# Second attention: for four units of nine the 16-bit probabilities come from a VectorE copy of the 32-bit exp

## The chip, the cores and the metric

The kernel runs on the 8 cores of one Trainium2 chip. Every core runs the same program on its own data, with no exchange between cores: two cores share one of four sequences of 1024 tokens, and each computes half of the last layer's rows. A core has TensorE (matmuls, into PSUM), VectorE, ScalarE (activation functions), GpSimd (which works on SBUF alone) and a queue of DMAs that SyncE issues. In the rows they are PE (PEld: its weight loads), DVE, ACT, POOL and SP. Each engine takes its instructions in the order in which the program lists them, and waits at a semaphore where one is named. The metric is the device time of the slowest core, in microseconds.

## The reference

A layer of four parts on x of 4 x 1024 x 128: a first attention, a feed-forward part with experts, a second attention, and the feed-forward part again. The change lies in the second attention (16 heads of 64, two extra "null" keys per head, a causal mask, a linear bias):

```
xn = (x - mu) * rsqrt(var + LN_EPS) * norm_g + norm_b
q = l2norm(xn @ Wq) * q_scale ; k = l2norm([null_k, x @ Wk]) * k_scale ; v = [null_v, x @ Wv]
sim = einsum('bhid,bhjd->bhij', q, k) * 8.0 + slopes * bias     # causal: -max above the diagonal
attn = softmax(sim)
out = einsum('bhij,bhjd->bhid', attn, v) ... @ Wout
x = x + out
```

## The kernel before

The second attention goes through its 16 heads in two passes of 8 (`hf` 0 and 1), each with a projection (`project_b`) and an attention (`attend_b`). The scores of one head, on and below the diagonal, are 36 blocks of 128 keys x 128 queries; four blocks make a *unit* of 128x512, and a head has nine (u = 0 to 8). For each unit:

- TensorE computes the scores into one of two PSUM tiles, `b_psS` (L1562, L1563, and the mask L1566). The row maximum is already subtracted there: it goes in as rows of `qb`.
- ScalarE takes exp of that tile twice: once rounded to 16 bits into `hi`, once in 32 bits into `full` (L1668). Both are rings of six units.
- `lo = full - hi`, in 16 bits, is made by GpSimd for units 0, 1, 5 and 7 (`LO_POOL`, L1724) and by VectorE for units 2, 3, 4, 6, 8 (`LO_DVE`, L1745).
- TensorE adds hi x v1, hi x v2 and lo x v1 into `b_psO` (L1597 to L1599), three units behind the scores (`LAG`).

Beside this runs the row maximum of the coming heads. TensorE computes their scores once more into `b_psM`, in six tiles (L1223, L1225); VectorE takes the maxima (L1253) and joins them with those of the null keys (L1262, into `nm`). GpSimd then makes, in eight small operations (L1704 to L1715, the function `maximum`), the parts of the maximum and of the null probabilities in `turn`; in between ScalarE takes the exp of the null scores (L1658). TensorE transposes `turn` (L1212), VectorE copies the result to `turned` (L1246), and a DMA stores it into `qb` for the next head's scores. Where this stands in the order of units is fixed by two tables: of head n+2 the tiles 0, 1, 2 go with units 6, 7, 8 (`EARLY`); of head n+1 the tiles 3 and 4 go with unit 0, tile 5 (with L1262) with unit 1, and the transpose and the copy with unit 5 (`LATE`). On VectorE the division of the finished output stands ahead of units 2 and 5 (L1271, L1273).

The order on each engine is that of the code; nothing is rearranged. GpSimd's loop for one head is: subtractions of units 0 and 1, then `maximum` of the next head, then the subtractions of units 5 and 7. ScalarE's null exp stands behind the exps of unit 2. VectorE's cast L1487 and its neighbours, of which rows are shown, belong to the projection ahead of the attention.

After the second pass `out_b` multiplies by Wout. There SyncE loads the experts' weights `tw1` and `tw2` for the last part into the memory of `qa` and `ka` (L1815), once all exps are done.

Of the kernel before, what the change touches and what calls it, by code (L numbers as in the profile page):

```python
# [711 lines left out]
def attend_a(nc, t, d):  # L712
# [46 lines left out]
    with ExitStack() as c:  # L759
# [226 lines left out]
        def _(pe):  # L986
# [143 lines left out]
RING = 6  # L1130
# [11 lines left out]
          "nm_ready nm_chain pool_chain lo_dve lo_pool pv_done o_ready o_inverted o_done turned_out out_copied "  # L1142
          "out_ready out_added v_ones").split()

# [358 lines left out]
def attend_b(nc, block, t, hf, last_out):  # L1503
# [14 lines left out]
    def unit(n, u):  # L1518
        return n * UNITS + u

    def use(n, k):
        return n * USES + k
# [14 lines left out]
    def _(pe):  # L1537
# [5 lines left out]
        def scores(n, par, u):  # L1543
# [11 lines left out]
            if unit(n, u) >= 2:  # L1555

                pe.wait_ge(s["exp_done"], unit(n, u) * 2 - 2)
            S = psS[(par + u) % 2]
# [10 lines left out]
        def values(n, par, u):  # L1569
# [16 lines left out]

            pe.wait_ge(s["exp_done"], unit(n, u) * 2 + 2)
            if u in LO_POOL:
                pe.wait_ge(s["lo_pool"], n * len(LO_POOL) + LO_POOL.index(u) + 1)
            else:  # L1590
                pe.wait_ge(s["lo_dve"], n * len(LO_DVE) + LO_DVE.index(u) + 1)
# [60 lines left out]
    def _(act):  # L1652
# [7 lines left out]
        def head(n, par):  # L1660
            for u in range(UNITS):

                act.wait_ge(s["s_ready"], unit(n, u) + 1)
                if unit(n, u) >= RING:
                    act.wait_ge(s["pv_done"], unit(n, u) - RING + 1)
                r = (3 * par + u) % RING
                for to in (hi, full):
                    a.activation(to[:, r, :], psS[(par + u) % 2][:], ACT.Exp).then_inc(s["exp_done"], 1)  # L1668
                if u == 2 and n < HALF - 1:
                    exp_null(n + 1)  # L1670
# [15 lines left out]
    def _(pool):  # L1686
# [31 lines left out]
        def head(n, par):  # L1718
            for i, u in enumerate(LO_POOL):
                if i == len(LO_POOL) // 2 and n < HALF - 1:  # L1720
                    maximum(n + 1)
                pool.wait_ge(s["exp_done"], unit(n, u) * 2 + 2)
                r = (3 * par + u) % RING
# [7 lines left out]
    def _(dve):  # L1731
        v = nc.vector

        def head(n, par):
            for u in range(UNITS):
# [4 lines left out]
                if u == 5:  # L1740
                    divide_b(nc, t, dve, hf, n, 0)
                if u not in LO_POOL:
                    dve.wait_ge(s["exp_done"], unit(n, u) * 2 + 2)
                    r = (3 * par + u) % RING
                    v.tensor_tensor(lo[:, r, :], full[:, r, :], hi[:, r, :], ALU.subtract).then_inc(s["lo_dve"], 1)  # L1745
# [57 lines left out]
def out_b(nc, block, t, d, out):  # L1803
# [7 lines left out]
    def _(sp):  # L1811

        sp.wait_ge(s["exp_done"], 2 * HALF * UNITS)
        for n in ("tw1", "tw2"):
# [3 lines left out]
    def _(pe):  # L1818

        pe.wait_ge(s["exp_done"], 2 * HALF * UNITS)  # L1820
        pe.wait_ge(s["use_done"], HALF * USES)
# [288 lines left out]
```

## Time and profile before

| | |
|---|---|
| median of 3 runs | 708.36 us (706.45 to 709.34) |
| span of the profiled execution, slowest core | 705.3 us (cores: 701.8 to 705.3); the profile gives no other time of it |
| busy, PE / DVE / ACT / POOL | 553.5 / 485.9 / 411.7 / 292.1 us |
| first pass of the attention | from about 387 to 490 us |
| second pass | from about 557 to 662 us |

The span runs from a core's first to its last instruction, and the median lies 3.1 us above it. Matmuls are pipelined and their records overlap, so a busy TensorE is not a TensorE at its peak. "Idle before" is idle time of the engine just ahead of an instruction, with the instruction whose end it waited for; idle time of an engine that others don't wait for costs nothing.

### The profile page before, as it was taken

Reading aid. Unit: us, or ns where it says so; the run is one execution under the profiler, and the core shown is the slowest. Engines: PE = TensorE matmul, PEld = TensorE weight load, DVE = VectorE, ACT = ScalarE, POOL = GpSimd, SP = SyncE. Lnnn points to the kernel's source line nnn. Section 1 sums busy time; section 2 is a strip of 40 time slices with the busy share of each in tenths; the row PEclk is TensorE's granted clock in tenths of the full one; section 3 lists DMA queues with packets and bytes.
Section 4 is the critical chain, followed back from the end, with each engine's and each line's share of the span. In section 5 each row is a group of like instructions: output and inputs, shape, how many; then the busy total and the mean of one; then the engine's idle time right before and its main releaser. Section 6 shows DMA issues by size and latency. Waiting matters only on the chain. (4 is left out here: it accounts for less than half of the span.)

```text
span 705.3 us, 14332 instructions; the slowest of 8 cores (701.8 to 705.3 us)
## 1 busy us (share of the span) xinstructions
PE 553.5 (78%) x5534; PEld 321.2 (46%) x5534; DVE 485.9 (69%) x878; ACT 411.7 (58%) x790; POOL 292.1 (41%) x413
## 2 busy tenths in 40 slices
PE   4231099999999987796866889988867889989976
PEld 3000012222222222464433777777335777878854
DVE  5571088888888700575997788785997478777375
ACT  4100067777777784344782677678684467677741
POOL 1100133554445442150762565564672255564253
PEclk9555579999999999787995999999995999999998
DMA  2596550100110003302245000000155000000430
GB/s 61 166 154 99 101 157 7 32 2 1 62 62 1 7 2 128 111 1 57 47 84 102 2 3 3 2 4 18 39 105 105 1 3 3 3 3 4 133 108 15
DMA packets 29621, 35.20 MB, mean 50 GB/s; under 512 B 6047, under 2 KB 23593, under 8 KB 28801
## 3 DMA queue, kind: packets, MB, share of 16 engines
q1 hardware_dynamic: 29555, 34.29, 21.0%
q8 instruction: 45, 0.74, 0.4%
q14 instruction: 21, 0.17, 0.1%
HBM read 24.91 MB, written 1.84 MB: 38 GB/s over the span
## 5 line engine op out<-in xcount | busy, mean ns | idle before, releaser
L894 ACT ACTIVATE aa_prob<-aa_psS 128x512 f32<-128x512 f32 x256 | 132.5, 602 | 104.1 <-PE aa_psS L1008 104.1
L913 DVE TENSOR_REDUCE aa_mx<-aa_psM 128x2 f32<-128x1024 f32 x128 | 150.2, 1221 | 40.8 <-PE aa_psM L1023 40.1
L1668 ACT ACTIVATE tb_hi<-b_psS 128x512 f16<-128x512 f32 x144 | 87.2, 605 | 63.7 <-PE b_psS L1563 37.9
L1724 POOL TENSOR_TENSOR tb_lo<-tb_full,tb_hi 128x512 f16<-128x512 f32 x64 | 73.9, 1156 | 97.7 <-ACT tb_full L1668 97.7
L1008 PE MATMUL aa_psS<-aa_q,aa_k 99*128 99x512 bf16 (+1 forms) x256 | 81.6, 396 | 24.4 <-DMA aa_q<-aa_mT 20.4
L1253 DVE TENSOR_REDUCE tb_nm<-b_psM 128x1 f32<-128x512 f32 (+7 forms) x128 | 90.3, 752 | 14.5 <-PE b_psM L1225 11.9
L1562 PE MATMUL b_psS<-tb_qa,tb_ka 128*128 128x128 f16 x576 | 89.9, 224 | 3.2 <-ACT tb_full L1668 2.9
L853 POOL TENSOR_TENSOR aa_prob<-aa_prob,aa_near 128x256 f32<-128x256 f32 x64 | 46.6, 727 | 109.2 <-ACT aa_prob L894 109.2
L1563 PE MATMUL b_psS<-tb_qb,tb_kb 94*128 94x128 f16 x576 | 89.8, 224 | 0.0
L1668 ACT ACTIVATE tb_full<-b_psS 128x512 f32<-128x512 f32 x144 | 87.3, 606 | 0.0
L1745 DVE TENSOR_TENSOR tb_lo<-tb_full,tb_hi 128x512 f16<-128x512 f32 x80 | 56.3, 703 | 19.2 <-ACT tb_full L1668 19.0
L1023 PE MATMUL aa_psM<-aa_k,aa_q 48*128 48x512 bf16 x256 | 54.0, 431 | 19.7 <-DMA aa_k<-parts 11.0
L1597 PE MATMUL b_psO<-tb_v,tb_hi 128*128 128x65 f16 x576 | 68.7, 197 | 0.9 <-POOL tb_lo L1724 0.9
L1599 PE MATMUL b_psO<-tb_v,tb_lo 128*128 128x65 f16 x576 | 68.7, 196 | 0.0
L1058 PE MATMUL aa_psO<-aa_prob,aa_vst 128*32 128x512 f32 x512 | 68.5, 609 | 0.1
L1598 PE MATMUL b_psO<-tb_v,tb_hi 128*128 128x64 f16 x576 | 68.5, 195 | 0.0
L1008 PEld LDWEIGHTS aa_psS<-aa_q,aa_k 99*128 99x128 bf16 (+1 forms) x256 | 20.0, 97 | 98.8 <-ACT aa_prob L894 52.9
L1223 PE MATMUL b_psM<-tb_kc,tb_qb 91*128 91x512 f16 x192 | 56.2, 372 | 5.3 <-DVE tb_nm L1253 3.1
L1562 PEld LDWEIGHTS b_psS<-tb_qa,tb_ka 128*128 128x128 f16 x576 | 56.3, 100 | 6.4 <-ACT tb_full L1668 5.1
L1597 PEld LDWEIGHTS b_psO<-tb_v,tb_hi 128*128 128x128 f16 x576 | 55.1, 99 | 5.5 <-ACT tb_hi L1668 1.1
L1563 PEld LDWEIGHTS b_psS<-tb_qb,tb_kb 94*128 94x128 f16 x576 | 57.5, 100 | 0.0
L1598 PEld LDWEIGHTS b_psO<-tb_v,tb_hi 128*128 128x128 f16 x576 | 54.4, 100 | 0.6 <-issue 0.3
(243 smaller groups left out, 1040.2 us busy)
## 6 DMA issues: line engine op xcount, KB each, us to landing
tw<-in_tw_dram SPq DMA_DIRECT2D x2, 2048.0 KB, 10.5
perm<-in_perm_dram SPq DMA_DIRECT2D x1, 2048.0 KB, 11.5
tb_kb<-tb_ka SPq DMA_DIRECT2D x8, 256.0 KB, 5.3
tb_ka<-tb_ka SPq DMA_DIRECT2D x8, 256.0 KB, 3.8
tb_qa<-in_tw_dram SPq DMA_DIRECT2D x1, 2048.0 KB, 10.3
tb_ka<-in_tw_dram SPq DMA_DIRECT2D x1, 2048.0 KB, 15.7
parts<-pa_parts SPq DMA_DIRECT2D x6, 256.0 KB, 2.3
aa_q<-in_a_qrows_dram SPq DMA_DIRECT2D x2, 768.0 KB
```

What stands on the lines that cost most here:

```text
L894: nc.scalar.activation(prob[:, kb % 4, h, half * 512:half * 512 + 512], psS[(at * 4 + 2 * h + half) % 3][:], ACT.Exp).then_inc(exp_done, 1)
L913: v.tensor_reduce(mx[:, tile % 2, :, tile // 2], psM[which][:].rearrange("p (h q) -> p h q", h=2), AX.X, ALU.max, negate=True).then_inc(us ...
L1008: mm.matmul(psS[at % 3][:], head(k, rows[h], i * 2 + h, kb * P, (kb + 1) * P), head(q, rows[h], i * 2 + h, half * 512, half * 512 + 512), ...
L1058: s = mm.matmul(psO[c4 * VW:(c4 + 1) * VW, :], vst[:, odd, kb, h, :], prob[:, kb % 4, h, half * 512:half * 512 + 512], start=(kb == 0), st ...
L1253: ins = v.tensor_reduce(nm[:, q:q + 1], M[:, col:col + (q + 1) * P], AX.X, ALU.max, negate=True)
L1562: m.matmul(out, row("ka", P, n, *keys), row("qa", P, n, *queries), start=True, stop=False)
L1563: ins = m.matmul(out, row("kb", B_ROWS, n, *keys), row("qb", B_ROWS, n, *queries), start=False, stop=(q != kb))
L1597: m.matmul(out, hi[:, r, cols], v1, start=False, stop=False, skip_group_check=True)
L1598: m.matmul(out[:, 0:DB], hi[:, r, cols], v2, start=False, stop=False, skip_group_check=True)
L1599: ins = m.matmul(out, lo[:, r, cols], v1, start=False, stop=(q == kb), skip_group_check=True)
L1668: a.activation(to[:, r, :], psS[(par + u) % 2][:], ACT.Exp).then_inc(s["exp_done"], 1)
L1724: p.tensor_tensor(lo[:, r, :], full[:, r, :], hi[:, r, :], ALU.subtract).then_inc(s["lo_pool"], 1)
```

## The change

For the units of `LO_POOL` ScalarE computes only the 32-bit exp. VectorE then copies `full` to `hi`, rounding to 16 bits, and counts a new semaphore `hi_cast`, on which GpSimd's subtraction and TensorE's value product wait. The copy stands in VectorE's queue at the place of its unit, behind the maxima that go with that unit. Since units now raise `exp_done` by one or two, a function counts what a unit needs. The load of `tw1` and `tw2` waits for the last value product instead of the last exp.

```diff
+    def exps(n, u):
+        return unit(n, u) + 1 + n * len(LO_DVE) + sum(v <= u for v in LO_DVE)
+    def cast(n, u):
+        return n * len(LO_POOL) + LO_POOL.index(u) + 1
...
-            pe.wait_ge(s["exp_done"], unit(n, u) * 2 + 2)
+            pe.wait_ge(s["exp_done"], exps(n, u))
             if u in LO_POOL:
+                pe.wait_ge(s["hi_cast"], cast(n, u))
...
-                for to in (hi, full):
+                for to in (hi, full) if u in LO_DVE else (full,):
                     a.activation(to[:, r, :], psS[(par + u) % 2][:], ACT.Exp).then_inc(s["exp_done"], 1)
...
-                pool.wait_ge(s["exp_done"], unit(n, u) * 2 + 2)
+                pool.wait_ge(s["hi_cast"], cast(n, u))
...
-                if u not in LO_POOL:
-                    dve.wait_ge(s["exp_done"], unit(n, u) * 2 + 2)
-                    r = (3 * par + u) % RING
+                dve.wait_ge(s["exp_done"], exps(n, u))
+                r = (3 * par + u) % RING
+                if u in LO_POOL:
+                    v.tensor_copy(hi[:, r, :], full[:, r, :]).then_inc(s["hi_cast"], 1)
+                else:
                     v.tensor_tensor(lo[:, r, :], full[:, r, :], hi[:, r, :], ALU.subtract).then_inc(s["lo_dve"], 1)
...
-        sp.wait_ge(s["exp_done"], 2 * HALF * UNITS)
+        sp.wait_ge(s["pv_done"], HALF * UNITS)
```

Two places show what moves. The first is VectorE from the copy of `turned` (unit 5) to the tiles of the row maximum that go with the next head's unit 0. Before:

```order
L1246 COPY tb_turned<-b_psM 128x128 [waits b0_pv_done,b0_m_loaded,b0_use_ready]
L1271 RECIPROCAL tb_rsum<-b_psO 128x4 [waits b0_o_ready]
L1273 TENSOR_TENSOR tb_o<-b_psO,tb_rsum 128x4x64 [waits b0_o_inverted]
L1253 TENSOR_REDUCE tb_nm<-b_psM 128x1 [waits b0_null_parts,b0_use_ready]
L1745 TENSOR_TENSOR tb_lo<-tb_full,tb_hi 128x512 [waits b0_exp_done]
L1253 TENSOR_REDUCE tb_nm<-b_psM 128x1 [waits b0_use_ready] x2
L1745 TENSOR_TENSOR tb_lo<-tb_full,tb_hi 128x512 [waits b0_exp_done]
L1253 TENSOR_REDUCE tb_nm<-b_psM 128x1 [waits b0_use_ready] x2
```

The same place now:

```order
L1246 COPY tb_turned<-b_psM 128x128 [waits b0_pv_done,b0_m_loaded,b0_use_ready]
L1271 RECIPROCAL tb_rsum<-b_psO 128x4 [waits b0_o_ready]
L1273 TENSOR_TENSOR tb_o<-b_psO,tb_rsum 128x4x64 [waits b0_o_inverted]
L1754 CAST tb_hi<-tb_full 128x512 [waits b0_exp_done]
L1253 TENSOR_REDUCE tb_nm<-b_psM 128x1 [waits b0_null_parts,b0_use_ready]
L1756 TENSOR_TENSOR tb_lo<-tb_full,tb_hi 128x512 [waits b0_exp_done]
L1253 TENSOR_REDUCE tb_nm<-b_psM 128x1 [waits b0_use_ready]
L1754 CAST tb_hi<-tb_full 128x512 [waits b0_exp_done]
L1253 TENSOR_REDUCE tb_nm<-b_psM 128x1 [waits b0_use_ready]
L1756 TENSOR_TENSOR tb_lo<-tb_full,tb_hi 128x512 [waits b0_exp_done]
L1253 TENSOR_REDUCE tb_nm<-b_psM 128x1 [waits b0_use_ready] x2
```

Two casts have come in, for unit 5 ahead of the first tile and for unit 7 ahead of the third.

The second place is VectorE at the end of the row maximum (tile 5, with unit 1), up to its own subtractions of units 2 to 4. Before:

```order
L1253 TENSOR_REDUCE tb_nm<-b_psM 128x1 [waits b0_use_ready]
L1253 TENSOR_REDUCE tb_nm<-b_psM 128x1
L1258 TENSOR_REDUCE tb_nmax<-b_psM 128x8
L1259 COPY tb_null<-b_psM 128x16
L1262 TENSOR_TENSOR tb_nm<-tb_nm,tb_nmax 128x8 [waits b0_use_done,b0_nm_chain]
L1271 RECIPROCAL tb_rsum<-b_psO 128x4 [waits b0_o_ready]
L1273 TENSOR_TENSOR tb_o<-b_psO,tb_rsum 128x4x64 [waits b0_o_inverted]
L1745 TENSOR_TENSOR tb_lo<-tb_full,tb_hi 128x512 [waits b0_exp_done] x3
```

The same place now:

```order
L1754 CAST tb_hi<-tb_full 128x512 [waits b0_exp_done]
L1253 TENSOR_REDUCE tb_nm<-b_psM 128x1 [waits b0_use_ready]
L1253 TENSOR_REDUCE tb_nm<-b_psM 128x1
L1258 TENSOR_REDUCE tb_nmax<-b_psM 128x8
L1259 COPY tb_null<-b_psM 128x16
L1262 TENSOR_TENSOR tb_nm<-tb_nm,tb_nmax 128x8 [waits b0_use_done,b0_nm_chain]
L1754 CAST tb_hi<-tb_full 128x512 [waits b0_exp_done]
L1271 RECIPROCAL tb_rsum<-b_psO 128x4 [waits b0_o_ready]
L1273 TENSOR_TENSOR tb_o<-b_psO,tb_rsum 128x4x64 [waits b0_o_inverted]
L1756 TENSOR_TENSOR tb_lo<-tb_full,tb_hi 128x512 [waits b0_exp_done] x3
```

The cast of unit 0 stands ahead of tile 5, that of unit 1 right behind L1262. GpSimd's own order is as it was: the subtraction of unit 1 still stands ahead of `maximum`.

## Rows read from the trace of the kernel before

**Rows 1.** Stages: from:to, us, then busy us (instructions) of each engine, clock, DMA
```profile
400.00:415.00 15.00, 13.64 (x274) 12.14 (x271) 12.92 (x24) 11.43 (x23) 8.56 (x13) 1.00 0.01 3
645.00:660.00 15.00, 13.62 (x292) 12.77 (x289) 8.46 (x17) 13.71 (x30) 8.16 (x11) 1.00 0.01 3
```

**Rows 2.** Timeline of VectorE, one turn: start, us, engine, line, operation [idle before]
```profile
423.74 0.23 DVE L1246 COPY tb_turned<-b_psM 128x128 f16<-128x128 f16 x1 [1.12 <-PE b_psO L1599]
...
424.66 1.22 DVE L1253 TENSOR_REDUCE tb_nm<-b_psM 128x1 f32<-128x1024 f32 x1
425.80 0.68 DVE L1745 TENSOR_TENSOR tb_lo<-tb_full,tb_hi 128x512 f16<-128x512 f32 x1
426.40 1.95 DVE L1253 TENSOR_REDUCE tb_nm<-b_psM 128x1 f32<-128x896 f32 x2
428.26 0.68 DVE L1745 TENSOR_TENSOR tb_lo<-tb_full,tb_hi 128x512 f16<-128x512 f32 x1
428.86 2.42 DVE L1253 TENSOR_REDUCE tb_nm<-b_psM 128x1 f32<-128x640 f32 x5
...
431.55 0.79 DVE L1262 TENSOR_TENSOR tb_nm<-tb_nm,tb_nmax 128x8 f32<-128x8 f32 x1
...
436.95 0.23 DVE L1246 COPY tb_turned<-b_psM 128x128 f16<-128x128 f16 x1 [1.40 <-PE b_psO L1599]
```

**Rows 3.** Timeline of GpSimd in the same turn
```profile
429.29 1.15 POOL L1724 TENSOR_TENSOR tb_lo<-tb_full,tb_hi 128x512 f16<-128x512 f32 x1 [1.48 <-ACT tb_full L1668]
431.15 1.16 POOL L1724 TENSOR_TENSOR tb_lo<-tb_full,tb_hi 128x512 f16<-128x512 f32 x1 [0.72 <-ACT tb_full L1668]
432.41 0.22 POOL L1704 TENSOR_TENSOR tb_nullx<-tb_null,tb_nm 128x16 f32<-128x16 f32 x1
...
435.69 0.21 POOL L1715 TENSOR_TENSOR tb_turn<-tb_nullp,tb_turn 128x16 f16<-128x16 f32 x1
```

**Rows 4.** Timeline of TensorE at the end of that turn
```profile
436.04 0.22 PE L1212 MATMUL b_psM<-wb_identh,tb_turn 128*128 128x128 f16 x1 [1.44 <-POOL tb_turn L1715]
```

**Rows 5.** The transpose's group by line: xcount | busy us, mean ns | idle before
```profile
L1212 PE MATMUL b_psM<-wb_identh,tb_turn 128*128 128x128 f16 x16 | 3.6, 226 | 21.5 <-POOL tb_turn L1715 21.5
```

**Rows 6.** The page's costliest groups: the 16-bit exp (the 32-bit is alike)
```profile
L1668 ACT ACTIVATE tb_hi<-b_psS 128x512 f16<-128x512 f32 x144 | 87.2, 605 | 63.7 <-PE b_psS L1563 37.9
```

**Rows 7.** Timeline of VectorE elsewhere: the projection's cast, and L1262 ahead of a pass
```profile
334.95 1.00 DVE L1487 CAST tb_lo<-tb_full 128x512 f16<-128x512 f32 x1
...
381.72 0.17 DVE L1262 TENSOR_TENSOR tb_nm<-tb_nm,tb_nmax 128x8 f32<-128x8 f32 x1
```

**Rows 8.** Timeline of GpSimd at those two places
```profile
334.40 1.27 POOL L1438 TENSOR_TENSOR tb_full<-tb_full,c 128x512 f32<-128x512 f32 x1 [6.31 <-DVE tb_full L1481]
...
381.96 0.22 POOL L1704 TENSOR_TENSOR tb_nullx<-tb_null,tb_nm 128x16 f32<-128x16 f32 x1 [9.25 <-DVE tb_nm L1262]
...
383.74 0.21 POOL L1715 TENSOR_TENSOR tb_turn<-tb_nullp,tb_turn 128x16 f16<-128x16 f32 x1
```

**Rows 9.** Stages with a lower granted clock (the number ahead of the last two)
```profile
445.00:460.00 15.00, 13.35 (x240) 11.82 (x237) 11.30 (x22) 10.07 (x21) 8.07 (x13) 0.89 0.01 3
...
630.00:645.00 15.00, 13.36 (x244) 11.83 (x241) 11.28 (x24) 10.07 (x22) 8.00 (x14) 0.89 0.01 3
450.00:452.00 2.00, 2.00 (x19) 1.47 (x17) 0.74 (x3) 0.58 (x2) 0.25 (x1) 0.50 0.03 8
```

**Rows 10.** Timeline of VectorE: the next two copies of `turned`
```profile
450.56 0.22 DVE L1246 COPY tb_turned<-b_psM 128x128 f16<-128x128 f16 x1 [1.79 <-PE b_psO L1599]
...
464.48 0.23 DVE L1246 COPY tb_turned<-b_psM 128x128 f16<-128x128 f16 x1 [1.12 <-PE b_psO L1599]
```

**Rows 11.** The page's DMA issues: out<-in, engine, xcount, KB each, us to landing
```profile
tb_ka<-in_tw_dram SPq DMA_DIRECT2D x1, 2048.0 KB, 15.7
```

**Rows 12.** Timeline of the end: SyncE's issue, and VectorE's first use of the weights
```profile
661.60 0.42 SPq L1815 DMA_DIRECT2D tb_ka<-in_tw_dram  x1
...
682.59 0.73 DVE L408 SCALAR_TENSOR_TENSOR f_mw<-tb_qa,f_g,w 128x128 f32<-128x128 f32 x2
```

## What the change should do to the time

> **What bounds the kernel now.** I read the stage table first, then one turn of the loop engine by engine, then the lines. The change touches only the two passes of the second attention. There the stage table shows no engine full by itself: in 15 us VectorE is busy 12.92, ScalarE 11.43 and TensorE 13.64, and only at the end of a pass does ScalarE come to 13.71 [rows 1]. So the limit has to be a chain that goes round, and one turn shows it.
>
> VectorE's rows of one head [rows 2] begin and end with its copy of `turned` (L1246), 13.21 us apart; all times below count from the first copy. It then works nearly without a gap: the first row maximum at +0.92, a subtraction for `lo` at +2.06, two more tiles at +2.66, a subtraction at +4.52, five reductions from +5.12, and the minimum L1262 from +7.81 to +8.60. GpSimd [rows 3] takes that over at +8.67 (L1704) with a chain of eight small operations that ends at +12.16 (L1715, 0.21 long). TensorE's transpose waited 1.44 us for exactly that [rows 4]; the line sums to 21.5 us in 16 [rows 5], and 0.91 us after the transpose's start the next copy begins. VectorE, then GpSimd's eight, then a piece of TensorE: that ring is the period. ScalarE is not in it; ahead of its first exps it idles 63.7 us in all [rows 6].
>
> **The change part by part.** *Removed:* 64 of 288 exps. One lasts 605 ns [rows 6], but they follow each other every 0.46 us where ScalarE is full (13.71 us for 30, [rows 1]), so 29 us leave ScalarE. Inside the ring this is worth nothing, for the ring does not wait there. It is worth something only where ScalarE is full: the two pass ends, from the last copy of `turned` on, with 12 units and 24 exps, of which five go (units 7, 0, 1, 5, 7): at most 5 x 0.46 = 2.3 us each, at least 0. I take 1.5 each, because TensorE's 13.62 of 15 us lies close behind [rows 1]: **-3 us**.
>
> *Added:* 64 copies on VectorE, four per head, written ahead of what comes next in its queue. The trace has no such copy unhindered. The nearest is the cast L1487 of the same 128x512 size: 1.00 us from 334.95, while a GpSimd operation ran until 334.40 + 1.27 = 335.67 [rows 7, 8]. It ends 0.28 us after that. So it was held until GpSimd was done, and 0.28 is what is left of it then. A VectorE operation of 8 elements takes 0.17 [rows 7], which gives 0.28 + 0.17 = 0.45 unhindered as an estimate; its neighbours start about 0.08 before its end, so 0.36 of queue. Ends: 0.28 and 1.00.
>
> The same hold is in the ring now. L1262 takes 0.17 when GpSimd is quiet [rows 7] and 0.79 where GpSimd's subtraction, 431.15 to 432.31, is running [rows 2, 3]: it ends 0.03 after it. The Trainium skill's page "SBUF — State Buffer" (section "SBUF: two separate sides") says that GpSimd and a VectorE operation with two operands in SBUF, or in a two-port mode, take one pair of ports by turns, each for a whole instruction; this trace agrees. The Trainium skill's page "Perfetto Trace Analysis" (section "Optimizing Scalar/DVE Operations") would move work away from VectorE when that is the full engine, so it speaks against this change; by it the time rises, as it does below from rows alone.
>
> *Replay of one turn.* (1) Cast of unit 5: goes in at +0.69, where VectorE now stands until +0.92 for TensorE's tile. It costs 0.13. (2) It releases GpSimd's subtraction later, +1.20 to +2.36, over the subtraction of VectorE due at 2.19: that waits, and VectorE is 0.18 late. (3) Cast of unit 7, 0.36; GpSimd's subtraction behind it runs +4.35 to +5.51 and holds VectorE's from 5.06: 0.86 late. (4) Cast of unit 0, 0.36; GpSimd runs +8.30 to +9.45, L1262 comes at +9.03 and is held until +9.48. Before, it ended at +8.60, so the minimum is 0.88 late; one hold of 0.6 has gone and another has come. (5) Now the expensive one. GpSimd's queue has the subtraction of unit 1 *ahead* of its eight operations. Before, this ran while the maximum was still being made (431.15, [rows 3]). Now it waits for the cast of unit 1, which stands *behind* L1262: cast to +9.83, subtraction +9.90 to +11.06, and L1704 starts at +11.1 where it started at +8.67. If VectorE's next subtraction gets in first, +11.65.
>
> (6) Something comes back. The eight take 435.90 - 432.41 = 3.49 us among three subtractions of VectorE [rows 3], but 383.95 - 381.96 = 1.99 us in peace [rows 8]. ScalarE has the null exp (which needs L1704) ahead of the exps of units 3 to 5, so these, and the subtractions that disturb GpSimd, come later too: unit 3's at about +12.9. So the eight run mostly in peace and end at +13.1 to +14.1 instead of +12.16. The scores of unit 5 wait for unit 3's exps, to +13.0, and stand ahead of the transpose: it cannot start before +13.45. Per turn that is 0.95 to 1.95; I take **+1.5**. Twelve full turns (six per pass): **+18**. In each pass's first head VectorE has gaps into which the early casts fall: +0.8 each, **+1.6**.
>
> *The clock.* Each turn TensorE stands before its transpose; after some of these gaps its granted clock falls to the lower level (0.50, 1.2 GHz, in 450 to 452, [rows 9]). Four stretches of 15 us show 0.89 for it, the first and the last stand there [rows 9]. One fall costs 1.1: the copy comes at 450.56, 13.61 after the last, and the next at 464.48, 13.92 [rows 10], each against the 13.21 of the turn ahead of it [rows 2]. Now TensorE stands 1.44 us there [rows 4]; in the replay it waits 0.95 and 0.75 for units 0 and 1 of GpSimd, 1.5 for unit 3's exp and 0.4 for the transpose, 3.6 in all. I expect the clock to fall in 10 or 11 of 14 turns; the cast of unit 5 lies in the time that VectorE then waits for its tile, so each costs 0.75: 8.3 less the 4.4 of the four now, **+3.9**. Ends: 0, and 14 x 1.1 - 4.4 = +11.
>
> *At no cost:* the copies of the experts' weights now wait for the last value product instead of the last exp, about 1.4 us later. The later of them is issued at 661.60 and lands 15.7 us after, 677.3 [rows 11, 12]; its first user comes after 682.59, so 5 us cover it. TensorE's new wait for a cast stands ahead of its wait for the subtraction that follows that cast, and its waits for exps only count otherwise.
>
> *Sum.* 18 + 1.6 + 3.9 - 3 = +20.5. The span shown is 705.3; the profile gives no other time for that execution, and the median 708.36 lies 3.1 above it. Taken as constant: 708.4 + 20.5 = 728.9, say **729 us**.
>
> **The rivals.** (a) *The holds vanish: no slower.* Should a cast take 0.28 and GpSimd be done before VectorE needs its second operand, (2) to (4) leave 0.56, and L1262 without its hold gives 0.6 back: the minimum comes at +8.6 as before. Cast, subtraction and L1704 then come 1.5 later, and eight operations in peace give 1.5 back. The ring stays, the pass ends give 3: 705. It decides at L1262: at 0.17 this case, at 0.5 or more mine. For it: the holds overlap by only 0.2 to 0.5 us. Against: in the replay all three meet, since a subtraction of 1.16 starts just behind each cast and the next reader of two operands comes 0.5 to 1.1 later. (b) *The full price.* The eight operations still meet three subtractions, 3.49: +2.4 per turn, 29; with 2 for the first heads, 7 for the clock and -3: +35, 743. For it: VectorE's three subtractions stand directly behind. Against: they lack their exps. (c) *ScalarE was the bound,* as the change reads: 64 x 0.46 = 29, less nothing: 679. Against: its idle time [rows 6] and the ring's rows, where TensorE waits for GpSimd and not for an exp.
>
> **How the numbers follow.** Forecast 729, chance 0.66; (b) 743, 0.20; (a) 705, 0.10; (c) 679, 0.04. The forecast's own bounds: 12 x 0.95 + 1 + 0 - 4 = +8, 717; 12 x 1.95 + 2 + 11 - 0 = +36, 745. The range leaves (a) and (c) out, which is 0.14, and reaches a little past the ends: 712 to 746. About 0.5%, 3.5 us, is what a measurement of this kernel can tell from none. Slower by more: forecast and (b), less a bit for the low end, 0.85. Case (a) lies at -0.4%: 0.08 within, the rest of it and (c) faster, 0.07.
>
> **What the profile will show.** Right: the copy L1246 comes every 14.5 to 15.5 us; the new cast lasts about 0.45 (held up to 1.0) and 64 of them stand in VectorE's lines; L1262 still lasts 0.4 to 0.8; L1704 starts about 1.5 us after L1262's end, with unit 1's subtraction between; the eight take 2.0 to 2.6; the transpose's wait for GpSimd is in part replaced by waits for `lo` and for exps; the granted clock of the two passes falls below 0.9 in most stretches; ScalarE's busy time drops by some 38 us with no gain in time. Wrong: turns of 13.2 with L1262 at 0.17 would be (a); eight operations at 3.5 would be (b); a pass whose middle gets shorter would mean that ScalarE held the ring and that I misread it.

## The result, and the profile after

The changed kernel takes 740.95 us (739.51 to 741.16, 4 runs) where the kernel before took 708.57 (706.45 to 709.34) beside it: ratio 1.045, 95% interval 1.043 to 1.048. That is slower by 32.4 us. The forecast was 729, +20.5; the time lies in the range of 712 to 746 and the sign was right, but the size fell short by 12 us, with the pass ends of the wrong sign.

The page of the changed kernel begins with the span and the busy times of the slowest core:

```profile
span 739.2 us, 14332 instructions; the slowest of 8 cores (733.8 to 739.2 us)
...
PE 572.5 (77%) x5534; PEld 330.9 (45%) x5534; DVE 518.9 (70%) x942; ACT 382.5 (52%) x726; POOL 286.6 (39%) x413
```

ScalarE gave up 29 us of busy time and VectorE took on 33; no engine comes near to full. One turn shows what happened. VectorE, from one copy of `turned` to the next, to be set beside [rows 2] (start us, us, engine, line, operation, idle before):

```profile
415.33 0.22 DVE L1246 COPY tb_turned<-b_psM 128x128 f16<-128x128 f16 x1 [0.81 <-PE b_psO L1608]
...
416.02 0.42 DVE L1754 CAST tb_hi<-tb_full 128x512 f16<-128x512 f32 x1
417.15 1.23 DVE L1253 TENSOR_REDUCE tb_nm<-b_psM 128x1 f32<-128x1024 f32 x1 [0.72 <-PE b_psM L1225]
418.30 0.68 DVE L1756 TENSOR_TENSOR tb_lo<-tb_full,tb_hi 128x512 f16<-128x512 f32 x1
...
419.89 0.42 DVE L1754 CAST tb_hi<-tb_full 128x512 f16<-128x512 f32 x1
...
421.10 1.00 DVE L1756 TENSOR_TENSOR tb_lo<-tb_full,tb_hi 128x512 f16<-128x512 f32 x1
...
423.81 0.41 DVE L1754 CAST tb_hi<-tb_full 128x512 f16<-128x512 f32 x1
...
425.02 0.46 DVE L1262 TENSOR_TENSOR tb_nm<-tb_nm,tb_nmax 128x8 f32<-128x8 f32 x1
425.41 0.41 DVE L1754 CAST tb_hi<-tb_full 128x512 f16<-128x512 f32 x1
...
426.29 1.31 DVE L1756 TENSOR_TENSOR tb_lo<-tb_full,tb_hi 128x512 f16<-128x512 f32 x1
428.93 0.69 DVE L1756 TENSOR_TENSOR tb_lo<-tb_full,tb_hi 128x512 f16<-128x512 f32 x1 [1.33 <-ACT tb_full L1677]
...
431.02 0.23 DVE L1246 COPY tb_turned<-b_psM 128x128 f16<-128x128 f16 x1 [0.42 <-PE b_psO L1608]
```

The turn, from copy to copy, is 15.69 long, against 13.21. Four casts stand in it. In GpSimd's rows of the same turn, to be set beside [rows 3], the subtractions of units 0 and 1 now wait for VectorE and not for ScalarE, and that of unit 1 stands between the minimum (VectorE, 425.02) and the eight small operations of `maximum`, below called the eight (427.01 to 429.97):

```profile
424.30 1.16 POOL L1733 TENSOR_TENSOR tb_lo<-tb_full,tb_hi 128x512 f16<-128x512 f32 x1 [2.75 <-DVE tb_hi L1754]
425.90 1.15 POOL L1733 TENSOR_TENSOR tb_lo<-tb_full,tb_hi 128x512 f16<-128x512 f32 x1 [0.44 <-DVE tb_hi L1754]
427.01 0.67 POOL L1713 TENSOR_TENSOR tb_nullx<-tb_null,tb_nm 128x16 f32<-128x16 f32 x1
...
428.95 0.72 POOL L1723 COPY tb_turn<-tb_turn 128x16 f16<-128x16 f16 x1
429.76 0.21 POOL L1724 TENSOR_TENSOR tb_turn<-tb_nullp,tb_turn 128x16 f16<-128x16 f32 x1
```

The groups by line (xcount | busy us, mean ns | idle before) give the same for all turns:

```profile
L1570 PE MATMUL b_psS<-tb_qa,tb_ka 128*128 128x128 f16 x576 | 96.6, 235 | 15.8 <-ACT tb_full L1677 15.8
L1733 POOL TENSOR_TENSOR tb_lo<-tb_full,tb_hi 128x512 f16<-128x512 f32 x64 | 74.5, 1164 | 138.6 <-DVE tb_hi L1754 138.6
L1606 PE MATMUL b_psO<-tb_v,tb_hi 128*128 128x65 f16 x576 | 72.6, 202 | 10.2 <-POOL tb_lo L1733 9.3 <-ACT tb_full L1677 0.4
L1754 DVE CAST tb_hi<-tb_full 128x512 f16<-128x512 f32 x64 | 26.4, 415 | 0.0
L1212 PE MATMUL b_psM<-wb_identh,tb_turn 128*128 128x128 f16 x16 | 3.8, 238 | 7.8 <-POOL tb_turn L1724 7.7
```

The transpose waits 7.8 us in all where it waited 21.5 [rows 5], but only because TensorE is now held earlier in the turn: 9.3 us by GpSimd's `lo` and 15.8 by exps. After that idle time its granted clock falls; the 0.50 below is its lower level, 1.2 GHz. Stretches of the changed kernel (columns as in [rows 1]; the clock is the third number from the end):

```profile
430.00:445.00 15.00, 12.95 (x220) 10.89 (x221) 12.22 (x25) 6.78 (x14) 6.29 (x11) 0.88 0.01 2
645.00:660.00 15.00, 12.54 (x213) 10.52 (x211) 11.79 (x23) 6.64 (x14) 6.33 (x12) 0.89 0.01 3
414.00:417.40 3.40, 3.36 (x35) 2.80 (x36) 1.83 (x6) 1.37 (x3) 0.88 (x1) 0.50 0.01 2
```

**Where the 32 us are**, as means of all 8 cores, from VectorE's copies L1246 and divisions L1273:

| | before | after | more |
|---|---|---|---|
| six full turns, first pass | 80.37 | 94.12 | 13.75 |
| six full turns, second pass | 81.33 | 94.19 | 12.86 |
| first head, first and second pass | 13.21, 16.39 | 14.36, 18.45 | 3.2 |
| pass ends, from the last copy to the last division | 16.44, 14.83 | 17.11, 16.15 | 2.0 |

The sum is 31.8 us. The rest of the program is unchanged: from the last division to the end it is 39.4 before and 39.6 after.

### The profile page after: what moved, and what is told of

Its sections match the earlier page's. It is cut to its first block and busy times, and to the rows that moved or that the text cites. A ratio compares the mean times of both kernels' runs of the same rounds, so it can differ in the third digit from the quotient of the medians.

```text
span 739.2 us, 14332 instructions; the slowest of 8 cores (733.8 to 739.2 us)
## 1 busy us (share of the span) xinstructions
PE 572.5 (77%) x5534; PEld 330.9 (45%) x5534; DVE 518.9 (70%) x942; ACT 382.5 (52%) x726; POOL 286.6 (39%) x413
## 5 line engine op out<-in xcount | busy, mean ns | idle before, releaser
L1733 POOL TENSOR_TENSOR tb_lo<-tb_full,tb_hi 128x512 f16<-128x512 f32 x64 | 74.5, 1164 | 138.6 <-DVE tb_hi L1754 138.6
L1570 PE MATMUL b_psS<-tb_qa,tb_ka 128*128 128x128 f16 x576 | 96.6, 235 | 15.8 <-ACT tb_full L1677 15.8
L1571 PE MATMUL b_psS<-tb_qb,tb_kb 94*128 94x128 f16 x576 | 97.1, 236 | 0.0
L1756 DVE TENSOR_TENSOR tb_lo<-tb_full,tb_hi 128x512 f16<-128x512 f32 x80 | 72.2, 904 | 29.5 <-ACT tb_full L1677 29.3
L1606 PE MATMUL b_psO<-tb_v,tb_hi 128*128 128x65 f16 x576 | 72.6, 202 | 10.2 <-POOL tb_lo L1733 9.3
L1677 ACT ACTIVATE tb_hi<-b_psS 128x512 f16<-128x512 f32 x80 | 47.6, 594 | 52.2 <-PE b_psS L1574 33.3
L1608 PE MATMUL b_psO<-tb_v,tb_lo 128*128 128x65 f16 x576 | 72.2, 200 | 0.0
L1607 PE MATMUL b_psO<-tb_v,tb_hi 128*128 128x64 f16 x576 | 72.1, 200 | 0.0
L1570 PEld LDWEIGHTS b_psS<-tb_qa,tb_ka 128*128 128x128 f16 x576 | 59.9, 106 | 18.1 <-ACT tb_full L1677 17.6
L1223 PE MATMUL b_psM<-tb_kc,tb_qb 91*128 91x512 f16 x192 | 60.3, 395 | 9.9 <-DVE tb_nm L1253 4.5
L1606 PEld LDWEIGHTS b_psO<-tb_v,tb_hi 128*128 128x128 f16 x576 | 57.1, 103 | 21.5 <-issue 14.4
L1607 PEld LDWEIGHTS b_psO<-tb_v,tb_hi 128*128 128x128 f16 x576 | 56.8, 104 | 0.5 <-issue 0.3
## 6 DMA issues: line engine op xcount, KB each, us to landing
tb_ka<-in_tw_dram SPq DMA_DIRECT2D x1, 2048.0 KB, 14.2
```

Source lines behind the costliest of these rows:

```text
L1570: m.matmul(out, row("ka", P, n, *keys), row("qa", P, n, *queries), start=True, stop=False)
L1571: ins = m.matmul(out, row("kb", B_ROWS, n, *keys), row("qb", B_ROWS, n, *queries), start=False, stop=(q != kb))
L1606: m.matmul(out, hi[:, r, cols], v1, start=False, stop=False, skip_group_check=True)
L1607: m.matmul(out[:, 0:DB], hi[:, r, cols], v2, start=False, stop=False, skip_group_check=True)
L1608: ins = m.matmul(out, lo[:, r, cols], v1, start=False, stop=(q == kb), skip_group_check=True)
L1733: p.tensor_tensor(lo[:, r, :], full[:, r, :], hi[:, r, :], ALU.subtract).then_inc(s["lo_pool"], 1)
```

## The experiments

All were run beside the kernel before, which took 709.0 to 712.0 us in these sets; what was expected counts from 708.4, so the ratios are what compares. "Turn" is the distance of two copies L1246 where the clock is full. In the kernel before it has two lengths: 13.21 as in [rows 2], in 34 of its 55 full turns at full clock on the 8 cores, and about 12.94 in the other 21, where the eight take 3.21 instead of 3.49. All differences below are taken from 13.21; from the mean, 13.11, a turn would grow by 0.1 more, and the clock's falls would have cost 1.2 us more before the change.

**1. The two halves apart.** First only the copies, on top of the kernel before:

```diff
-                if u not in LO_POOL:
-                    dve.wait_ge(s["exp_done"], unit(n, u) * 2 + 2)
+                dve.wait_ge(s["exp_done"], unit(n, u) * 2 + 2)
+                if u in LO_POOL:
+                    c = n * len(LO_POOL) + LO_POOL.index(u)
...
+                    v.tensor_copy(t["spare"][:, c % 2, :], full[:, r, :]).then_inc(s["spared"], 1)
+                else:
```

> Kernel before with only VectorE's share of the change: both exps of every unit stay, and VectorE makes the 64 copies of units 0, 1, 5 and 7 into a spare tile that nobody reads, so that GpSimd and TensorE wait for what they waited for before. Theory A (VectorE's own time lies in the turn): the minimum of a turn ends 0.9 later, the unit-1 difference on GpSimd still runs beside the maximum, so GpSimd's small operations start 0.9 later and stay 3.5 long; 12 turns of +0.9 to +1.7 and heads of +1, so 720 to 731 us. Theory B (the copies cost by the waits that they add, GpSimd and TensorE for the copy, not by VectorE's time): 708 to 713 us.

Then only ScalarE's relief, on top of the changed kernel and from the second head of each pass on (56 of the 64 exps):

```diff
-                pool.wait_ge(s["hi_cast"], cast(n, u))
+                pool.wait_ge(s["exp_done"], exps(n, u))
...
-                if u in LO_POOL:
-                    v.tensor_copy(hi[:, r, :], full[:, r, :]).then_inc(s["hi_cast"], 1)
-                else:
+                if u not in LO_POOL:
```

> Changed kernel with only ScalarE's share of the change: the 16-bit exps of units 0, 1, 5 and 7 are left out from the second head of each pass on (56 of the 64) and no copy takes their place; GpSimd's differences wait for the 32-bit exp and read whatever an earlier unit left in the slot. VectorE is as before. Theory A (the turn is VectorE, GpSimd's small operations, TensorE's transpose; ScalarE enters only through its null exp in the middle): the small operations take 2.0 to 2.6 instead of 3.5 us, 12 turns of -0.9 to -1.5 and pass ends of -1 each, so 687 to 697 us. Theory B (ScalarE paced the units in most of the stage): 679 us or less. Theory C (ScalarE's time was all hidden): 706 to 710 us.

The copies alone: ratio 1.007 (1.004 to 1.010), 5 us, turn 13.65. The relief alone: 0.977 (0.969 to 0.984), so 16 us *faster*, turn 12.12. The first is at the upper end of theory B's time, not theory A's: 64 copies in VectorE's queue cost 5 us when nobody waits for them. They do what the replay said to the minimum, only less (it ends 9.20 after the turn's start, against 8.60), and the small operations follow it directly, 0.61 later than before. With the copies alone (core 2; the turn starts at 426.53), VectorE's minimum, then GpSimd's first and last small operation:

```profile
435.27 0.46 DVE L1262 TENSOR_TENSOR tb_nm<-tb_nm,tb_nmax 128x8 f32<-128x8 f32 x1
```
```profile
435.81 0.33 POOL L1704 TENSOR_TENSOR tb_nullx<-tb_null,tb_nm 128x16 f32<-128x16 f32 x1
...
438.48 0.65 POOL L1715 TENSOR_TENSOR tb_turn<-tb_nullp,tb_turn 128x16 f16<-128x16 f32 x1
```

The second speaks against a sentence of the prediction: relief of ScalarE *is* worth something in the ring. With the relief alone (core 4; the turn starts at 418.26), VectorE's minimum, then GpSimd's subtraction of unit 1 and the first and last of the eight:

```profile
426.07 0.30 DVE L1262 TENSOR_TENSOR tb_nm<-tb_nm,tb_nmax 128x8 f32<-128x8 f32 x1
```
```profile
425.19 1.16 POOL L1734 TENSOR_TENSOR tb_lo<-tb_full,tb_hi 128x512 f16<-128x512 f32 x1 [0.71 <-ACT tb_full L1678]
426.45 0.22 POOL L1714 TENSOR_TENSOR tb_nullx<-tb_null,tb_nm 128x16 f32<-128x16 f32 x1
...
429.11 0.22 POOL L1725 TENSOR_TENSOR tb_turn<-tb_nullp,tb_turn 128x16 f16<-128x16 f32 x1
```

Unit 1's subtraction comes 6.93 after the turn's start instead of 7.41, so it is done sooner and holds the minimum for less (0.30 instead of 0.79); the eight start at 8.19 instead of 8.67 and take 2.88 instead of 3.49. What moved unit 1 is its own spared exp: ScalarE starts on unit 1 at 6.25 after the turn's start in both kernels, but makes two exps before, and only the 32-bit one here. Before (turn of [rows 2], from 423.74), and with the relief alone:

```profile
429.99 0.60 ACT L1668 ACTIVATE tb_hi<-b_psS 128x512 f16<-128x512 f32 x1 [0.78 <-PE b_psS L1563]
430.49 0.59 ACT L1668 ACTIVATE tb_full<-b_psS 128x512 f32<-128x512 f32 x1
```
```profile
424.51 0.60 ACT L1678 ACTIVATE tb_full<-b_psS 128x512 f32<-128x512 f32 x1 [1.27 <-PE b_psS L1573]
```

The two halves add up to -11 us, both together make +32. The difference, some 43 us, arises only where the copy stands between an exp and GpSimd's subtraction, which then gets its input through VectorE's queue. As differences of the four kernels, 28 us of it lie in the turns at full clock (12 x (14.93 - 13.65 - 12.12 + 13.21), with 14.93 from run 3) and some 9 in the clock; the rest is in first heads and pass ends.

**2. Which copy, and its place.** The change for unit 1 alone, for units 0, 5 and 7 alone, and for all four with those of units 0 and 1 earlier in VectorE's queue. The first two set the list of units, `(1,)` here and `(0, 5, 7)` in the other:

```diff
 LO_POOL = (0, 1, 5, 7)
+CAST = (1,)
...
-                for to in (hi, full) if u in LO_DVE else (full,):
+                for to in (full,) if u in CAST else (hi, full):
```

> The change for unit 1 alone: VectorE copies unit 1, the other eight units have two exps. Theory A (the difference of unit 1 stands ahead of the maximum in GpSimd's queue and waits for a copy that stands behind the minimum): the small operations start 1.5 to 2.5 later with unit 1 alone, and are 0 to 0.5 shorter; turns +1.0 to +2.0, so 720 to 733 us. Theory B (the cost is in proportion to VectorE's time, a quarter of the copies a quarter of the loss): 714 to 718 us.

> The change for units 0, 5 and 7 alone: unit 1 keeps two exps, and GpSimd's difference of unit 1 needs no copy. Theory A: the minimum ends 0.9 later, the small operations start right behind it and are 0.5 to 1.0 shorter, as ScalarE has fewer exps in front of its null exp; turns of 0 to +0.6, so 708 to 717 us. Theory B (in proportion to the copies, three quarters of the loss): 730 to 735 us.

The third moves two copies:

```diff
...
+                places = [None] + ahead(n, u) if u == 1 else ahead(n, u)[:1] + [None] + ahead(n, u)[1:] if u == 0 else ahead(n, u)
+                for place in places:
+                    if place:
+                        take_max_b(nc, t, dve, hf, *place)
+                        continue
+                    dve.wait_ge(s["exp_done"], exps(n, u))
+                    v.tensor_copy(hi[:, r, :], full[:, r, :]).then_inc(s["hi_cast"], 1)
+                if u in (0, 1):
+                    continue
...
```

> The changed kernel with the same 64 copies, but VectorE makes that of unit 0 between the tiles 3 and 4 and that of unit 1 ahead of tile 5, so that GpSimd's differences of units 0 and 1 run beside the maximum again. Theory A (the place of these copies in VectorE's queue makes GpSimd late): the small operations start 9.2 to 9.8 after the turn's start instead of 11.9, turns of 13.3 to 14.3, so 714 to 724 us. Theory B (the number of copies and holds decides, not their place): 733 to 741 us.

Unit 1 alone: 1.013 (1.008 to 1.018), turn 13.52. Units 0, 5 and 7: 1.026 (1.021 to 1.032), turn 14.45. Both expectations of mine missed, in opposite directions; the share of the copies (a quarter, three quarters) is nearer for both. GpSimd's rows tell why. Units 0, 5 and 7 alone (core 2, turn from 455.80, at full clock):

```profile
464.01 2.27 POOL L1738 TENSOR_TENSOR tb_lo<-tb_full,tb_hi 128x512 f16<-128x512 f32 x2 [2.75 <-DVE tb_hi L1761]
466.25 0.67 POOL L1715 TENSOR_TENSOR tb_nullx<-tb_null,tb_nm 128x16 f32<-128x16 f32 x1
```

The subtraction of unit 0, held back to 8.21 by its copy, pushes that of unit 1 behind the minimum as well, though unit 1 has no copy: the eight start at 10.45. I had blamed unit 1's copy for what unit 0's already does in these rows; no run has unit 0's copy alone. In the turn, these three copies make +1.24, unit 1's makes +0.31 by itself and +0.48 on top of them (14.93, run 3). With unit 1 alone (core 3, turn from 427.60) the copy is made at 7.89, as the minimum is no longer held:

```profile
435.99 1.16 POOL L1738 TENSOR_TENSOR tb_lo<-tb_full,tb_hi 128x512 f16<-128x512 f32 x1 [1.69 <-DVE tb_hi L1761]
437.10 0.67 POOL L1715 TENSOR_TENSOR tb_nullx<-tb_null,tb_nm 128x16 f32<-128x16 f32 x1
```

The eight start 0.83 later (9.50) and end only 0.30 later (12.46). With the copies of units 0 and 1 earlier the time is 727.15 us, ratio 1.022 (1.018 to 1.027), 14 us less than the changed kernel, turn 14.47 (core 7, turn from 428.34):

```profile
435.49 1.16 POOL L1733 TENSOR_TENSOR tb_lo<-tb_full,tb_hi 128x512 f16<-128x512 f32 x1 [1.70 <-DVE tb_hi L1752]
437.01 1.16 POOL L1733 TENSOR_TENSOR tb_lo<-tb_full,tb_hi 128x512 f16<-128x512 f32 x1 [0.36 <-DVE tb_hi L1752]
438.27 0.22 POOL L1713 TENSOR_TENSOR tb_nullx<-tb_null,tb_nm 128x16 f32<-128x16 f32 x1
```

The place of two copies in a queue is therefore worth 14 of the 32 us; by the turns, 12 x (14.93 - 14.47) = 5.5 of them are the turn at full clock, about as much again is fewer falls of the clock (34 of 96 full turns have a full clock, against 2 in the changed kernel), and 2 lie in the first heads. The ratio is just at theory A's upper end (1.022 x 708.4 = 724), the turn a little above it: the minimum now stands behind all four copies (it ends at 9.85), the eight start at 9.93, and among three subtractions of VectorE they take 3.48 again. In 12 of those 34 turns they take 3.21, and the turn is about 14.2.

**3. The clock.** In the changed kernel, matmuls that nobody reads fill TensorE's idle time:

```diff
+        def filler(count):
+            for _ in range(count):
+                m.matmul(psO[0][:, 260:388], t["identh"][:], t["identh"][:], start=False, stop=False, skip_group_check=True)
...
+            if u == 5 and n < HALF - 1:
+                filler(18)
...
+                    if k == USES - 1:
+                        filler(6)
                     max_scores_b(nc, t, pe, hf, h, k)
+                if u == 1 + LAG and n < HALF - 1:
+                    filler(10)
```

> The changed kernel with work for TensorE in the idle time of each turn: 34 matmuls of 128 columns into columns of psO0 that nobody reads, ahead of the product of unit 1, the scores of unit 5 and the transpose. Theory A (the half clock that follows this idle time costs 0.6 to 1.0 us in a turn, the distance of the turns of 14.45 and 15.44 in the run of units 0, 5 and 7): 12 turns and the pass ends, -7 to -14 us on the changed kernel, 727 to 734 us. Theory B (TensorE waits later for what it had lost, the ring does not feel the clock): -2 to +3 us, 738 to 744 us.

730.58 us (ratio to the kernel before 1.027, 1.021 to 1.033), 10 us less than the changed kernel: theory A. The granted clock is 1.00 in every stretch of the first pass, and the full turns there are 14.92 to 14.98. One such stretch of core 7:

```profile
430.00:445.00 15.00, 14.04 (x266) 12.11 (x263) 12.79 (x27) 7.71 (x15) 7.10 (x12) 1.00 0.02 5
```

This run also gives the changed kernel's turn without the clock. VectorE's minimum and next copy, and GpSimd's first and last small operation (turn from 429.90):

```profile
438.83 0.46 DVE L1262 TENSOR_TENSOR tb_nm<-tb_nm,tb_nmax 128x8 f32<-128x8 f32 x1
...
444.83 0.22 DVE L1246 COPY tb_turned<-b_psM 128x128 f16<-128x128 f16 x1 [0.43 <-PE b_psO L1614]
```
```profile
440.82 0.67 POOL L1723 TENSOR_TENSOR tb_nullx<-tb_null,tb_nm 128x16 f32<-128x16 f32 x1
...
443.56 0.21 POOL L1734 TENSOR_TENSOR tb_turn<-tb_nullp,tb_turn 128x16 f16<-128x16 f32 x1
```

A full turn costs 14.93 - 13.21 = 1.72 more, and the clock the rest: (94.12 + 94.19) - 12 x 14.93 = 9.2 us in the changed kernel, where it cost (80.37 + 81.33) - 12 x 13.21 = 3.2 before. The same 34 matmuls in the kernel before:

> The kernel before with the same 34 filler matmuls in each turn. Its turns are 13.2 in a stretch of full clock and 13.4 in the mean of all: theory A (the clock's falls cost the difference), -2 to -4 us on the kernel before. Theory B (the fillers ahead of the product of unit 1 are no longer hidden, as TensorE waits less there than in the changed kernel): +2 to +8 us.

Ratio 1.000 (0.995 to 1.005): neither theory's time. The trace shows what the fillers bring and where it is lost. In the second pass the clock is 1.00, and the six full turns take 79.09 instead of 81.33, so the falls of the clock did cost time there; but the stretch from the last division of the first pass to the first copy of the second takes 57.8 instead of 55.7, and the two first heads 0.9 more together. What lengthens these stays open.

**4. The pass ends.** The change in the last head of each pass alone:

```diff
...
-                for to in (hi, full) if u in LO_DVE else (full,):
+                for to in (hi, full) if u in LO_DVE or n < HALF - 1 else (full,):
...
```

> The change in the last head of each pass alone; all other heads have two exps for every unit. Theory A (in a pass's end copies and differences of VectorE and GpSimd hold each other, and the last products wait for them): the ends grow as in the changed kernel, +0.5 and +1.4, so +1 to +3 us on the kernel before. Theory B (the forecast: ScalarE is full there, half its relief comes through): -1.5 for each end, so -2 to -4 us. Theory C (the ends of the changed kernel are longer only by the half clock that its turns leave behind): -1 to +1 us.

Ratio 1.005 (1.002 to 1.009). At full clock the ends go from 16.19 to 16.41 and from 14.48 to 15.25 us: theory A in sign, with +1.0 instead of +1.9 for both (in the changed kernel the copies of units 5 and 7 of the head ahead lie in the end as well; here they don't). The waits that TensorE has ahead of its value products at the second end are 0.87 us before, and here (core 2):

```profile
654.16 0.19 PE L1609 MATMUL b_psO<-tb_v,tb_hi 128*128 128x65 f16 x1 [0.53 <-POOL tb_lo L1739]
...
660.15 0.19 PE L1609 MATMUL b_psO<-tb_v,tb_hi 128*128 128x65 f16 x1 [1.04 <-POOL tb_lo L1739]
```

Both wait for GpSimd, whose input now comes through VectorE, and the two engines hold each other: one cast takes 1.21 us, to 652.79, while GpSimd's subtraction runs until 652.51. That is the rule of the Trainium skill's page "SBUF — State Buffer" (section "SBUF: two separate sides"), by which whichever of the two starts first keeps the shared ports for its whole instruction; this trace agrees for GpSimd's subtraction, which started 0.23 before the cast. The other direction is in the changed kernel's rows above: L1723 takes 0.72 and ends 0.05 after the subtraction of VectorE that started 0.02 before it (428.93 to 429.62).

```profile
651.58 1.21 DVE L1762 CAST tb_hi<-tb_full 128x512 f16<-128x512 f32 x1 [0.31 <-ACT tb_full L1680]
```
```profile
651.35 1.16 POOL L1739 TENSOR_TENSOR tb_lo<-tb_full,tb_hi 128x512 f16<-128x512 f32 x1 [0.96 <-DVE tb_hi L1762]
```

ScalarE, which had been full there, stands 0.3 to 0.4 us ahead of most units for scores: the limit passed to TensorE at once. With the relief alone (run 1) the ends are 15.72 and 13.94 at full clock, so sparing the exps brings about 0.5 us in each, which the copies and the waits for them more than take back. Of the 0.5% only 1.0 us is the ends': the stretch behind the last division is longer too (41.0 instead of 39.4), in all cores alike. There the second half of VectorE's layer norm begins 0.37 later, and its last four operations take 2.06 instead of 1.21, beside GpSimd's. What delays it stays open; in the changed kernel it begins as before the change.

**5. Relief without that wait.** Four kernels look for a place where one exp can be spared and nobody waits. Unit 5 alone with VectorE's copy; units 5 and 7, then units 0 and 1, with the copy on GpSimd ahead of its own subtraction; units 2, 3 and 4, whose subtraction is VectorE's own. The core of the second and third, and of the last:

```diff
+                pool.wait_ge(s["exp_done"], exps(n, u))
+                if u in CAST:
+                    p.tensor_copy(hi[:, r, :], full[:, r, :]).then_inc(s["hi_cast"], 1)
+                    pool.wait_ge(s["hi_cast"], cast(n, u))
```
```diff
+                    if u in CAST:
+                        v.tensor_copy(hi[:, r, :], full[:, r, :]).then_inc(s["hi_cast"], 1)
+                        dve.wait_ge(s["hi_cast"], cast(n, u))
                     v.tensor_tensor(lo[:, r, :], full[:, r, :], hi[:, r, :], ALU.subtract).then_inc(s["lo_dve"], 1)
```

> The change for unit 5 alone, whose copy stands at the start of VectorE's turn, where VectorE waits for TensorE anyway. Theory A (a copy that delays neither the minimum nor GpSimd's differences of units 0 and 1 is free, and ScalarE's relief of one exp in nine reaches the turn): -0.2 to -0.5 us in a turn, -2 to -6 us on the kernel before. Theory B (GpSimd's difference of unit 5 moves into VectorE's difference of unit 6, and the gain goes): -1 to +3 us.

> Units 5 and 7 with one exp, but the 16-bit copy on GpSimd, in the same queue and right ahead of the difference that reads it; VectorE as before. Theory A (GpSimd is idle for over 2 us ahead of each of these two units in a turn, and no engine waits for another's copy): units 0 and 1 reach GpSimd earlier, -0.3 to -0.8 us in a turn, -3 to -9 us on the kernel before. Theory B (GpSimd's copy of 128x512, unknown, takes over 1.2 us or holds VectorE's differences): 0 to +8 us.

> Units 0 and 1 with one exp, their 16-bit copies on GpSimd right ahead of its differences (such a copy took 0.61 to 0.81 us in the run of units 5 and 7); VectorE as before. With units 5 and 7 relieved the turn stayed at 13.22. Theory A (it was the relief of units 0 and 1 that shortened the turns of the run without exps: the exps of units 2 and 3 and the null exp come 0.5 earlier): the small operations start 8.6 to 9.0 after the turn's start instead of 8.67 and take 2.9 instead of 3.5 us, turns of 12.6 to 13.0, so -2 to -7 us on the kernel before. Theory B (the two copies push the difference of unit 1 and the small operations back by their whole 1.2 to 1.6 us): turns of 13.8 to 14.8, +6 to +18 us.

> Other units than in the change: the kernel before with one exp and a VectorE copy for units 2, 3 and 4, whose differences are VectorE's own; GpSimd waits for nothing new, and the copies stand behind the minimum, in time that VectorE has free. Theory A (ScalarE's relief is worth 1.3 us in a turn where no engine waits for a copy): turns -0.5 to -1.2, so -6 to -14 us on the kernel before. Theory B (the copies and differences hold GpSimd's small operations in the same stretch): -1 to +6 us.

| one exp for | copy on | ratio (95%) | turn |
|---|---|---|---|
| unit 5 | VectorE | 1.002 (0.999 to 1.005) | 13.36 |
| units 5, 7 | GpSimd | 1.005 (1.001 to 1.008) | 13.22 |
| units 0, 1 | GpSimd | 1.006 (1.002 to 1.009) | 13.40 |
| units 2, 3, 4 | VectorE | 1.013 (1.007 to 1.018) | 13.45 |

None is faster than the kernel before. (In the first three the turn has two lengths, as before the change; the table has the more frequent one. In the others, of 13.1, 12.94 and 13.12, the eight take 3.21.) With units 5 and 7 on GpSimd the turn keeps its length to 0.01 us although two exps are gone: their relief ends in ScalarE's idle time. So in run 1 it was unit 1's relief that shortened the turn, by its earlier subtraction, as the rows there say; where GpSimd has to make the copies of units 0 and 1 (0.63 and 0.61 us) the minimum is held until 8.78 instead of 8.60, the eight start at 8.86, and the turn grows by the same 0.19. Neither theory had that turn. With units 2 to 4 VectorE's copies and subtractions follow each other without a gap, and the eight take 3.73 among them. GpSimd's copy, unit 7's and unit 5's (core 6):

```profile
428.14 0.81 POOL L1736 CAST tb_hi<-tb_full 128x512 f16<-128x512 f32 x1 [1.66 <-ACT tb_full L1679]
...
437.85 0.61 POOL L1736 CAST tb_hi<-tb_full 128x512 f16<-128x512 f32 x1
```

## Why the prediction fell short

**The ring, and what bounds the kernel: right, with one wrong sentence.** VectorE, GpSimd's eight, TensorE's transpose set the turn before and after. "Inside the ring this is worth nothing, for the ring does not wait there" was wrong: GpSimd's subtraction of unit 1 waits for ScalarE's exp, and the minimum is held until that subtraction ends. Run 1 shows 1.1 us a turn (13.21 to 12.12): 0.48 as the eight start earlier, 0.61 as fewer of them are held. It changed no term of the sum, for the copies take this path away from ScalarE: in the changed kernel GpSimd waits for VectorE in all 138.6 us of its idle time ahead of L1733. VectorE was full neither before (12.92 of 15 us) nor after (12.22), so the advice for a full VectorE that the prediction counted against the change has no part in this rise.

**The cast's price: right.** Estimated 0.45, between 0.28 and 1.00; measured 415 ns in the mean of 64, with no idle time ahead. That 0.28 us is left of a held one once GpSimd is done, was seen again at a pass end: 652.79 - 652.51.

**Replay steps (1) to (4): right to 0.1 us.** At full clock (run 3) the first maximum comes 0.10 later (forecast 0.13), the tile behind unit 6's subtraction 0.16 (0.18), that behind unit 8's 0.81 (0.86), and the minimum ends 0.79 later (0.88); it takes 0.46 instead of 0.17, until unit 0's subtraction is done.

**Steps (5) and (6): the order of events right, its cause too narrow, the turn mis-sized, 1.72 instead of 1.5.** The case "if VectorE's next subtraction gets in first" came true in the rows shown: it starts at 426.29 behind unit 1's on GpSimd, takes 1.31, and L1713 is held for 0.67; at full clock it starts at 10.92 and ends at 11.59, where it ended at 8.89. The eight take 2.95 and not 2.0 to 2.6: two holds remain, that one and one of 0.72 by unit 3's subtraction at 428.93, where I had counted on peace for most of the eight. They end at 13.87, inside the 13.1 to 14.1. Twelve turns: +20.6 instead of +18. Step (5) put the 1.6 us between the minimum and the eight down to the copy of unit 1. By run 2 that copy makes 0.31 to 0.48 of the 1.72, and the other three make 1.24 without it. So the sum of the turn came near with a part of its cause wrong.

**The clock: the price near in the mean, the number of turns too low.** A fall costs 0.76 us in the rows above (the minimum begins 9.69 after the copy, 8.93 at full clock), which is also the mean of all full turns, and 1.4 in those of 16.3; forecast 0.75, and the loss shown is where it was put, at VectorE's wait for the first tile (0.72). But 94 of the 96 full turns have some of the lower clock in them, where 10 or 11 of 14 were expected. In the full turns it grew from 3.2 to 9.2 us, +6.0 where +3.9 stood.

**First heads: half of it missed,** +3.2 instead of +1.6, most of the rest in the second pass (18.45 against 16.39). In the first pass it is again the place of units 0 and 1: with their copies early the first head is 13.25 in the mean, as before (13.21). In the second it is not: there it stays at 17.74, and copies that nobody waits for already make 18.07 (run 1).

**Pass ends: the failed step.** "I take 1.5 each" was a gain of 3 us; it became a loss of 2.0. The premise was right, ScalarE is full there, and TensorE's 13.62 of 15 was even named as next. But I let 1.5 of each end's relief through where 0.5 came through even with no copy at all (runs 1 and 4), and gave the copies in a pass's end, and the wait for them, no price at all: they cost 1.2 in the first end and 1.9 in the second (at full clock 15.72 and 13.94 against 16.87 and 15.82, runs 1 and 3). This is the largest miss: 5 of the 12 us.

**Smaller signs.** L1713 starts 1.5 after the minimum's end, the turns are 14.9 without and 15.7 with the clock's share (14.5 to 15.5 said), the clock of 15 us is below 0.9 or little above. ScalarE's busy time fell by 29 and not by 38, as its records overlap. The load at no cost: the second load of weights goes out at 697.84 and lands 14.2 us later, at 712.0; the first to read it is GpSimd, at 717.93.

The sum by its terms: 20.6 + 6.0 + 3.2 + 2.0 = 31.8, against 18 + 3.9 + 1.6 - 3 = 20.5. Of the rivals, (b) has the nearer time (743) but not its mechanism: the eight did not stay at 3.49. (a) is out, as L1262 took 0.46 in the full turns. (c) is out: even without any copy the time only fell by 16 us with 56 of the 64 exps gone, not by 0.46 for each.

## What to carry to other kernels

Before work moves to another engine, ask who will wait in that engine's *queue*: 64 copies cost 5 us of time on their own, and some 43 more, the clock's share among them, once GpSimd's input had to pass through VectorE's queue; moving two of them forward gave 14 back. Relief of an engine counts only where a chain reads its result late: the four exps of a turn gave 1.1 us, by unit 1's, and those of units 5 and 7 gave nothing. And where one engine is full and the next one nearly so, count on little of the gain (0.5 of at most 2.3 us here) and on the full price of the added work.

## What was not expected of the hardware

A GpSimd operation on 8 or 16 elements, 0.2 us by itself, takes 0.53 to 0.76 when it meets a subtraction of VectorE, and how many of the eight are held depends on where VectorE's three subtractions fall: 2.88 to 3.73 us for the same eight operations in the turns shown here. TensorE's clock could be kept at 1.00 through a pass with matmuls that nobody reads, in time in which it would have stood idle; that gave 10 us in the kernel whose full turns lost 9, and nothing measurable in the one that lost 3, where other stretches took back what the turns gained.
